# Biases of the first FFN's experts: gathered per token and added by VectorE, or added by TensorE products

## The chip, the cores and the metric

The kernel runs on one core of a Trainium2 chip. The metric is device time in microseconds for one execution. Engines are named as in the profile: PE is TensorE, DVE is VectorE, ACT is ScalarE, POOL is GpSimd, SP issues DMAs.

## The reference, cut to what matters

Two layers over 512 tokens of 128 features (`x`), with an adjacency matrix of 512 x 512. Each layer is an attention block and a mixture of experts, with a residual around both. The change touches the first layer's mixture:

```
x = x + gnn0(layernorm(x), adj)
# first FFN (E = 8 experts, hidden 512, input layernorm(x))
H      = gelu(xf @ W1 + b1)                    # 512 x 512, the same hidden rows for all experts
probs  = softmax(H @ Wg + bg)                  # 512 x 8
assign = argmax(probs)
for e in range(8):
    y   = H @ Wd[e] + bd[e]                    # bd: 8 x 128, the biases
    out = out + where(assign == e, probs[:, e] * y, 0)
x = x + out
x = x + gnn1(layernorm(x), adj)                # cosine attention
x = x + ffn1(layernorm(x))                     # top 2 of 8 experts
```

Each token takes the output of one expert, weighted with its probability. The bias of that expert is weighted in the same way.

## The kernel before

The 512 tokens are four tiles of 128 (t = 0 to 3), in two halves (hf). Products of float32 numbers are made of a high part in a reduced format and a low part (the rest): high by high, high by low and low by high, three products for one. So weights and activations are split, by ScalarE and GpSimd for the weights (`split`, `high_part`), by ScalarE and VectorE for the hidden rows (`hidden_first`, `hidden_low`, line 977). Every engine has its own program in an order written by hand; the engines meet at semaphores (`S[...]`), and an engine that waits holds all that stands behind in its program.

In the first FFN all eight experts are computed for all tokens. For a tile, four experts (a `half`) of 128 features make one PSUM bank of 512 columns. The products of a tile (`experts_by_part` for tiles 0 and 2, `experts_tile` for 1 and 3, `last_experts` for the second half of tile 3, all through `mm`, line 1301) are summed in the bank. The sum begins with the biases: `expert_bias` multiplies a selector `sel` (128 x 128, ones in rows 0 and 32) with `bd_st`, whose row 0 has the high part and row 32 the low part of the eight biases, so that every token gets every expert's bias. In `last_experts` the same product is written in two halves of 256 columns. `bd_st` is made early: SP loads the biases broadcast over 64 partitions into the space of `part` (line 405), ScalarE casts them (line 703), GpSimd subtracts for the low part (line 524). `sel` is a part of the `late` constants, copied by a DMA of SP (line 412).

VectorE turns the bank into the output rows: `gate` is the probability at the chosen expert and 0 elsewhere, and `combine(t, half)` adds four experts' columns times their gate to `x2` (`add_expert`, line 1075), each sum waiting for the one before. Before that VectorE finds the top expert (`first_logits`, `first_tops`, which writes the expert's number to `topi` and signals `tops_read`) and the gates (`first_gates`, with `prec` = 1 / sum of exponentials, which is the probability of the chosen expert), in two calls: tiles 0 and 1, then 2 and 3.

TensorE's order around the change: tile 0 with the second half of the attention woven in, tile 1 with `rows_back(1)` (transposes, line 1452) and the second half's hidden rows, tile 2 with `features_back(0)` and `features_back(1)` (transposes of the finished `x2`, line 1610) and the second logits, tile 3 with `keys_queries` and `keys_back` (line 1639, transposes of normalised keys of the next layer's attention), then `features_back(3)`. `features_back(t)` needs `combine(t, 1)` done.

`keys_back(t)` needs this chain: `keys_queries(t)` on TensorE, `lengths(t)` on ScalarE, `bound(t)` on VectorE (line 1098), `norms(t)` on GpSimd (the power -1/2, line 471), `keys_normed(t)` on ScalarE (line 754). GpSimd's program there, in order: split of chunk 13, `power("ln2b")`, wait for the normalised rows, splits 14 to 20 (lines 463 and 464, two halves each), `power("f0")` (line 452), splits 21 and 22, `power("f1")`, `norms(0)`, split 23, `norms(1)`. The plain DMAs that GpSimd issues itself are early ones that stack keys (line 332).

## Time and profile before

| | us |
|---|---|
| median of 3 runs | 154.18 |
| lowest and highest | 153.84, 154.86 |
| the profiled execution, device time | 153.97 |
| its span, first to last instruction | 152.2 |

TensorE is busy 143.4 us of the span, VectorE 113.9, ScalarE 94.2, GpSimd 88.5. The first FFN fills about 50 to 88 us, the second layer's attention goes to about 98 us, the second FFN from 102 us to the end. The span is read with the device time beside it: 1.8 us lie around it.

### The profile page before, as it was taken

How to read it: one execution, taken by the hardware profiler on the slowest of the kernel's cores; microseconds unless marked ns; L12 is line 12 of the kernel's file. 1: busy time of each engine (PE TensorE's matmuls, PEld its weight loads, DVE VectorE, ACT ScalarE, POOL GpSimd, SP SyncE). 2: the span in 40 equal slices, each digit the busy share in tenths (PEclk: the TensorE clock that was granted, in tenths of full speed). 3: DMA queues.
4: the chain of work that ended last, by engine and by line, in shares of the span. 5: the costliest groups of instructions: out<-in, count | busy, mean ns of one | idle time of the engine just before them, and what ended most of it. 6: DMA issues, size and time to landing. Idle time of an engine off the chain costs nothing.

```text
span 152.2 us, 2663 instructions
## 1 busy us (share of the span) xinstructions
PE 143.4 (94%) x846; PEld 107.8 (71%) x846; DVE 113.9 (75%) x327; ACT 94.2 (62%) x189; POOL 88.5 (58%) x124
## 2 busy tenths in 40 slices
PE   7698899999999999999899999989999999999991
PEld 2246576557786678887678987767878888888880
DVE  3779899768564269669978972625996999999973
ACT  3267769358689976179334367659895865775600
POOL 8779999999987999799477452350000033033030
PEclk9999999999999999999999999999999999999998
DMA  4997748992001776000000000000002690000002
GB/s 163 335 277 197 164 94 277 328 298 76 4 2 22 267 249 227 0 0 0 2 4 0 0 0 4 0 0 0 0 6 72 184 277 26 0 0 0 4 0 69
DMA packets 8093, 13.81 MB, mean 91 GB/s; under 512 B 1224, under 2 KB 2248, under 8 KB 8016
## 3 DMA queue, kind: packets, MB, share of 16 engines
q1 hardware_dynamic: 7392, 13.06, 28.1%
q0 software_dynamic: 288, 0.30, 0.9%
q10 hardware_dynamic: 400, 0.30, 0.7%
q8 instruction: 7, 0.11, 0.3%
q14 instruction: 6, 0.05, 0.1%
HBM read 11.86 MB, written 0.28 MB: 80 GB/s over the span
## 4 chain that ended last, share of the span: by engine, by line
PE 70%; DVE 15%; issue 5%; DMA 4%; ACT 2%; POOL 1%; POOLq 1%; DVEq 0%; SPq 0%
PE ps L1301 65%; DMA q_st<-h_lo 2%; DVE x L1075 2%; DMA x_sb<-in_x 2%; DVE w_hi L1212 1%; DVE ps L928 1%; PE ps L1367 1%; POOL root L452 1%; DVE part L1248 1%; ACT big L836 1%; POOLq L120 1%; DVE h_lo L977 1%; DVE x L1257 1%; DVE h_lo L1212 1%; DVE xn L896 1%
## 5 line engine op out<-in xcount | busy, mean ns | idle before, releaser
L486 POOL TENSOR_TENSOR o_sb<-o_sb,part 128x512 f32<-128x512 f32 x5 | 6.9, 1382 | 38.1 <-DVE part L1248 32.5
L928 DVE CUSTOM_DVE_ANT_0 ps<-ps,mask 128x512 f32<-128x512 f32 x32 | 22.1, 702 | 5.0 <-PE ps L1301 4.8
L836 ACT ACTIVATE big<-ps,early_sb 128x512 f32<-128x512 f32 x32 | 20.7, 682 | 8.1 <-PE ps L1301 8.1
L616 ACT ACTIVATE big<-ps 128x1024 f32<-128x1024 f32 x16 | 16.4, 1027 | 6.3 <-PE ps L1301 6.0
L1301 PE MATMUL ps<-q_st,k_st 128*128 128x256 f32 x64 | 18.3, 374 | 0.0
L1301 PE MATMUL ps<-k_st,q_st 96*128 96x512 f32 x32 | 14.2, 454 | 1.5 <-DVE mx L928 1.1
L1301 PE MATMUL ps<-maskT,identb 128*128 128x512 bf16 (+3 forms) x42 | 15.0, 357 | 0.0
L1301 PE MATMUL ps<-w_hi,h_hi 128*128 128x512 f32 (+1 forms) x36 | 14.1, 392 | 0.0
L1301 PE MATMUL ps<-w_lo,h_hi 128*128 128x512 f32 (+1 forms) x36 | 13.2, 368 | 0.0
L1212 DVE TENSOR_TENSOR h_lo<-big,h_hi 128x512 fp32r<-128x512 f32 x16 | 12.5, 811 | 0.9 <-ACT h_hi L844 0.6
L1301 PEld LDWEIGHTS ps<-q_st,k_st 128*128 128x128 f32 x64 | 12.5, 195 | 0.9
L1212 DVE TENSOR_TENSOR w_hi<-big,w_hi 128x512 fp32r<-128x512 f32 x16 | 12.4, 810 | 0.5 <-ACT w_hi L844 0.2
L1301 PE MATMUL ps<-w_hi,h_lo 128*128 128x512 f32 (+1 forms) x36 | 12.0, 374 | 0.5 <-DVE h_lo L977 0.5
L1075 DVE SCALAR_TENSOR_TENSOR x<-ps,gate,x 128x128 f32<-128x128 f32 x32 | 11.2, 350 | 1.0
L452 POOL TENSOR_TENSOR root<-base,minus_half 128x1 f32<-128x1 f32 (+2 forms) x10 | 6.4, 650 | 9.2 <-DVE base L1180 5.3
L463 POOL TENSOR_TENSOR w_lo<-w_raw,w_hi 128x256 fp32r<-128x256 f32 x12 | 8.9, 742 | 1.0
L464 POOL TENSOR_TENSOR w_lo<-w_raw,w_hi 128x256 fp32r<-128x256 f32 x12 | 9.0, 750 | 0.0
L1301 PEld LDWEIGHTS ps<-k_st,q_st 96*128 96x128 f32 x32 | 5.9, 188 | 4.3 <-issue 2.0
L1301 PEld LDWEIGHTS ps<-w_hi,h_lo 128*128 128x128 f32 x36 | 6.6, 188 | 2.0 <-DVE h_lo L977 0.9
L1301 PE MATMUL ps<-big,v_sb 128*32 128x256 f32 x128 | 7.9, 383 | 0.0
L495 POOL TENSOR_SCALAR mask<-adj_sb 128x512 bf16<-128x512 int32 x4 | 7.7, 1929 | 0.3
L460 POOL TENSOR_SCALAR w_hi<-w_raw 128x512 fp32r<-128x512 f32 x12 | 7.9, 655 | 0.0
(261 smaller groups left out, 392.1 us busy)
## 6 DMA issues: line engine op xcount, KB each, us to landing
w_raw<-in_chunks SPq DMA_DIRECT2D x12, 256.0 KB, 6.4
w_raw<-w_rows SPq DMA_DIRECT2D x8, 256.0 KB, 4.5
adj_sb<-in_adj SPq DMA_DIRECT2D x4, 256.0 KB, 5.0
k_raw<-in_chunks SPq DMA_DIRECT2D x4, 256.0 KB, 3.4
big<-in_chunks SPq DMA_DIRECT2D x4, 256.0 KB, 3.6
late_sb<-in_late SPq DMA_DIRECT2D x1, 540.5 KB, 5.7
q_raw<-in_chunks SPq DMA_DIRECT2D x2, 256.0 KB, 5.4
early_sb<-in_early SPq DMA_DIRECT2D x1, 387.0 KB, 3.9
```

Source lines behind the costliest of these rows:

```text
L452: nc.gpsimd.tensor_tensor(root[:, a:b], base[:, a:b], minus_half[:, 0:b - a], ALU.pow)\
L460: then(nc.gpsimd.tensor_scalar(hi, raw, 1.0, 0.0, ALU.mult, ALU.add))
L463: nc.gpsimd.tensor_tensor(lo[:, half_cols(0)], raw[:, half_cols(0)], hi[:, half_cols(0)], ALU.subtract)
L464: nc.gpsimd.tensor_tensor(lo[:, half_cols(1)], raw[:, half_cols(1)], hi[:, half_cols(1)], ALU.subtract)\
L486: nc.gpsimd.tensor_tensor(acc[:, :], acc[:, :], part[:, e % 2, :], ALU.add).then_inc(S["acc_made"], 1)
L495: nc.gpsimd.tensor_scalar(mask[:, t, :], adj_sb[:, t, :], 0.0, MASKED, ALU.is_equal, ALU.mult)\
L616: nc.scalar.activation(big[:, 2 * h:2 * h + 2, :], ps[:, b:b + 2, :], ACT.Exp, scale=DH ** -0.5)\
L836: nc.scalar.activation(whole[:, c, :], ps[:, (c + 1) % 4, :], ACT.Gelu, bias=e_("fb1", i, E * KT)).then_inc(S["h_act"], 1)
L928: nc.vector.tensor_tensor_reduce(out=ps[:, n % 2, :], in0=ps[:, n % 2, :], in1=mask[:, t, :], scale=1.0, scalar=-3e38, op0=ALU.add, op1=AL ...
L1075: return nc.vector.scalar_tensor_tensor(out=x2[:, t, :], in0=ps[:, bank, i * D:(i + 1) * D], scalar=gate[:, t, e:e + 1], in1=(x1 if e == 0 ...
L1212: nc.vector.tensor_tensor(low[:, c, :], whole[:, c, :], high[:, c, :], ALU.subtract)\
L1301: return nc.tensor.matmul(out_, lhsT, rhs, start=start, stop=stop, skip_group_check=True)
```

## The change

The selector, `bd_st`, its DMA, its cast, its subtraction and its memset go, and with them the products `expert_bias` and the two halves in `last_experts`; the first product of each bank now starts the sum. In their place the biases stay in DRAM as 8 rows of 128, and GpSimd issues four gathers, one for each tile (`bias_rows`): each of the 128 tokens of a tile gets the row that `topi` names, into `bd_row`. VectorE adds it, times `prec`, with one more instruction for each tile (`add_bias`), at the places in `BIASED`: after `combine` (0, 1), (1, 0), (2, 1) and (3, 0). `bias_rows(0)` stands behind the split of chunk 14, `bias_rows(1)` between `norms(0)` and the split of chunk 23.

```diff
-N_LATE = _place(LATE, [("wo", D), ("w1", HID), ("wg0", KT * E), ("wkq", 2 * D), ("wg1", E), ("b2T", E), ("sum8", E), ("bg0", 1),
-                       ("sel", P)])
+N_LATE = _place(LATE, [("wo", D), ("w1", HID), ("wg0", KT * E), ("wkq", 2 * D), ("wg1", E), ("b2T", E), ("sum8", E), ("bg0", 1)])
...
+BIASED = [(0, 1), (1, 0), (2, 1), (3, 0)]
...
-        bd_st = sb("bd_st", [P, E * D], F32R)
+        bd_row = sb("bd_row", [P, T, D])
...
-            sp.dma_start(bd_sb, bd.partition_broadcast(2 * BLOCK)).then_inc(S["ld_bd"], 16)
...
-            sp.wait_ge(S["ld_late"], 16)
-            sp.dma_start(sel[:, :].bitcast(F32), l_("sel")).then_inc(S["sel_made"], 16)
...
-            low = slice(BLOCK, 2 * BLOCK)
-            pool.wait_ge(S["bd_hi"], 1)
-            pool.wait_ge(S["xbo_made"], 1)
-            nc.gpsimd.tensor_tensor(bd_st[low, :], bd_sb[low, :], bd_st[low, :], ALU.subtract)\
-                .then_inc(S["bd_made"], 1)
-            pool.wait_ge(S["bd_made"], 1)
...
             pool.wait_ge(S["ln2"], 4)
-            for c in range(14, 21):
+            split(14)
+
+            def bias_rows(hf):
+
+                pool.wait_ge(S["tops_read"], hf + 1)
+                for t in (2 * hf, 2 * hf + 1):
+                    nc.gpsimd.indirect_dma_start(
+                        out=bd_row[:, t, :], out_offset=None, in_=bd,
+                        in_offset=bass.IndirectOffsetOnAxis(ap=topi[:, t, 0:1], axis=0)).then_inc(bias_there[t], 16)
+
+            bias_rows(0)
+            for c in range(15, 21):
                 split(c)
             power("f0")
             split(21)
             split(22)
             power("f1")
             norms(0)
+            bias_rows(1)
             split(23)
             norms(1)
...
-                if k == 4:
-                    act.wait_ge(S["ld_bd"], 16)
-                    nc.scalar.copy(bd_st[0:2 * BLOCK, :], bd_sb).then_inc(S["bd_hi"], 1)
...
-            nc.vector.memset(bd_st[2 * BLOCK:P, :].bitcast(F32), 0.0).then_inc(S["zeroed_w"], 1)
...
+            def add_bias(t):
+                dve.wait_ge(bias_there[t], 16)
+                return nc.vector.scalar_tensor_tensor(out=x2[:, t, :], in0=bd_row[:, t, :], scalar=prec[:, t:t + 1],
+                                                      in1=x2[:, t, :], op0=ALU.mult, op1=ALU.add)
+
             def combine(t, half):
...
+                if (t, half) in BIASED:
+                    then(ins)
+                    ins = add_bias(t)
                 ins.then_inc(S["combined"], 1)
...
-            def expert_bias(t, half):
-                mm(ps[:, TILE_BANK[t] + half, :], sel[:, :], bd_st[:, half * EH * D:(half + 1) * EH * D], True, False)
...
-                mm(ps[:, bank, front], sel[:, :], bd_st[:, EH * D + 2 * P * i:EH * D + 2 * P * (i + 1)], True, False)
...
-        "bd": g["L0_ffn_bd"].reshape(-1),
+        "bd": g["L0_ffn_bd"],
```

On GpSimd, behind `power("f1")`, the program before has the first roots (`rs`), the two halves of split 23 (`w_v_53` is the low part of chunk 23's weights) and the second roots:

```order
L452 TENSOR_TENSOR root<-base,minus_half 128x1
L471 TENSOR_TENSOR rs<-rs,minus_half 128x2
L463 TENSOR_TENSOR w_v_53<-v_sb,w_v_53 128x256
L464 TENSOR_TENSOR w_v_53<-v_sb,w_v_53 128x256
L471 TENSOR_TENSOR rs<-rs,minus_half 128x2
```

and the program after:

```order
L448 TENSOR_TENSOR root<-base,minus_half 128x1
L467 TENSOR_TENSOR rs<-rs,minus_half 128x2
L536 DMA bd_row<-in_bd,topi 128x128 x2
L459 TENSOR_TENSOR w_v_53<-v_sb,w_v_53 128x256
L460 TENSOR_TENSOR w_v_53<-v_sb,w_v_53 128x256
L467 TENSOR_TENSOR rs<-rs,minus_half 128x2
```

The two gathers of tiles 2 and 3 now stand between the first roots and the split, and the second roots have both behind them in the queue.

On VectorE, from the second half of tile 2's sums to the third bound, before:

```order
L1075 SCALAR_TENSOR_TENSOR x2<-ps,gate,x2 128x128 x4
L877 BN_STATS stats<-x2 128x6
L886 BN_AGGR mv<-stats 128x2
L889 TENSOR_SCALAR base<-mv 128x1
L1075 SCALAR_TENSOR_TENSOR x2<-ps,gate,x1 128x128
L1075 SCALAR_TENSOR_TENSOR x2<-ps,gate,x2 128x128 x5
L896 TENSOR_SCALAR f_sb<-x2,mv,root 128x128 x2
L1075 SCALAR_TENSOR_TENSOR x2<-ps,gate,x2 128x128 x2
L1098 SCALAR_TENSOR_TENSOR rs<-base,ss 128x2
```

and after:

```order
L1072 SCALAR_TENSOR_TENSOR x2<-ps,gate,x2 128x128 x4
L1078 SCALAR_TENSOR_TENSOR x2<-bd_row,prec,x2 128x128
L875 BN_STATS stats<-x2 128x6
L884 BN_AGGR mv<-stats 128x2
L887 TENSOR_SCALAR base<-mv 128x1
L1072 SCALAR_TENSOR_TENSOR x2<-ps,gate,x1 128x128
L1072 SCALAR_TENSOR_TENSOR x2<-ps,gate,x2 128x128 x3
L1078 SCALAR_TENSOR_TENSOR x2<-bd_row,prec,x2 128x128
L1072 SCALAR_TENSOR_TENSOR x2<-ps,gate,x2 128x128 x2
L894 TENSOR_SCALAR f_sb<-x2,mv,root 128x128 x2
L1072 SCALAR_TENSOR_TENSOR x2<-ps,gate,x2 128x128 x2
L1103 SCALAR_TENSOR_TENSOR rs<-base,ss 128x2
```

Each of the two tiles has one sum more, before its statistics or between its two halves. On TensorE the programs differ in the nine products `ps<-bd_st,sel` alone.

## Rows read from the trace of the kernel before

**Rows 1.** The page, chain that ended last, share of the span by engine.
```profile
PE 70%; DVE 15%; issue 5%; DMA 4%; ACT 2%; POOL 1%; POOLq 1%; DVEq 0%; SPq 0%
```
**Rows 2.** Stretches: us, busy PE, PEld, DVE, ACT, POOL (instructions), clock, DMA share, GB/s.
```profile
20.00:50.00 30.00, 29.59 (x234) 20.44 (x236) 21.28 (x70) 21.87 (x31) 27.62 (x40) 1.00 0.46 139
...
80.00:88.00 8.00, 8.00 (x54) 7.21 (x53) 7.26 (x28) 3.10 (x16) 4.61 (x7) 1.00 0.00 0
```
**Rows 3.** The chain in order of time, 64 to 100 us: start, us, what.
```profile
65.24 0.23 PE ps L1452 x2
...
72.14 1.32 DVE h_lo L977
...
73.50 0.73 PE ps L1301 x2
```
**Rows 4.** TensorE's timeline: start, us, line, operation, count, idle before.
```profile
62.80 0.39 PE L1301 MATMUL ps<-bd_st,sel 128*128 128x512 f32 x1
63.03 0.39 PE L1301 MATMUL ps<-w_hi,h_hi 128*128 128x512 f32 x1
...
78.55 0.27 PE L1610 MATMUL ps<-early_sb,x 128*128 128x128 f32 x1
...
84.44 0.28 PE L1639 MATMUL ps<-early_sb,big 128*128 128x128 f32 x1
...
88.67 0.27 PE L1610 MATMUL ps<-early_sb,x 128*128 128x128 f32 x1
```
**Rows 5.** VectorE: the low parts (ns, min/median/max), then its timeline.
```profile
L977 DVE TENSOR_TENSOR h_lo<-part,h_hi x8: 408/425/1308, 52.1 to 74.0; 128x256 fp32r<-128x256 f32 x8
```
```profile
72.14 2.31 DVE L977 TENSOR_TENSOR h_lo<-part,h_hi 128x256 fp32r<-128x256 f32 x4
...
74.98 3.04 DVE L1075 SCALAR_TENSOR_TENSOR x<-ps,gate,x 128x128 f32<-128x128 f32 x8
...
82.78 1.50 DVE L1075 SCALAR_TENSOR_TENSOR x<-ps,gate,x 128x128 f32<-128x128 f32 x4
...
87.77 0.74 DVE L1075 SCALAR_TENSOR_TENSOR x<-ps,gate,x 128x128 f32<-128x128 f32 x2
```
**Rows 6.** GpSimd: its plain DMAs (ns, min/median/max), then its timeline.
```profile
L332 POOL DMA_DIRECT2D k_st<-h_hi x6: 484/486/764, 11.3 to 14.0; - x6
```
```profile
63.35 0.73 POOL L463 TENSOR_TENSOR k_st<-k_raw,k_st 128x256 fp32r<-128x256 f32 x1 [0.72 <-DVE xn L896]
...
72.42 0.74 POOL L464 TENSOR_TENSOR w_big<-big,w_big 128x256 fp32r<-128x256 f32 x1
75.14 0.55 POOL L452 TENSOR_TENSOR root<-base,minus_half 128x1 f32<-128x1 f32 x1 [1.97 <-DVE base L889]
...
80.62 0.70 POOL L471 TENSOR_TENSOR rs<-rs,minus_half 128x2 f32<-128x2 f32 x1 [1.24 <-DVE rs L1098]
81.28 0.75 POOL L463 TENSOR_TENSOR w_v<-v_sb,w_v 128x256 fp32r<-128x256 f32 x1
81.98 0.75 POOL L464 TENSOR_TENSOR w_v<-v_sb,w_v 128x256 fp32r<-128x256 f32 x1
82.95 0.70 POOL L471 TENSOR_TENSOR rs<-rs,minus_half 128x2 f32<-128x2 f32 x1 [0.22 <-DVE rs L1098]
```
**Rows 7.** What makes and uses the biases: ns (min/median/max), first and last start.
```profile
L1301 PE MATMUL ps<-bd_st,sel x9: 277/390/504, 53.9 to 85.4; 128*128 128x512 f32 x7, 128*128 128x256 f32 x2
...
L703 ACT CAST bd_st<-part x1: 1048/1048/1048, 36.8 to 36.8; 64x1024 fp32r<-64x1024 f32 x1
L524 POOL TENSOR_TENSOR bd_st<-part,bd_st x1: 2362/2362/2362, 43.8 to 43.8; 32x1024 fp32r<-32x1024 f32 x1
```
**Rows 8.** DMA: GpSimd's queue (packets, MB, share), its issues (KB, us to landing).
```profile
q0 software_dynamic: 288, 0.30, 0.9%
...
k_st<-h_hi POOLq DMA_DIRECT2D x6, 32.0 KB, 2.4
```
**Rows 9.** ScalarE's timeline: the second scaling of keys.
```profile
83.68 0.37 ACT L754 ACTIVATE big<-ps,rs 128x128 f32<-128x128 f32 x1 [0.29 <-POOL rs L471]
```

More of the change, by code:

```diff
@@ L154, in build @@
         identb = sb("identb", [P, P], BF16)
-        sel = sb("sel", [P, P], F32R)
         msgT = sb("msgT", [P, N])
@@ L185, in build @@
         part = sb("part", [P, 2, N])
-        bd_sb = part[0:2 * BLOCK, :, :].rearrange("p a b -> p (a b)")
         idle = sb("idle", [P, P], BF16)
@@ L271, in build @@
         names = """ld_x ld_base ld_all ld_keys ld_wv ld_late ld_rows ld_ones ones_made ones_first st_out mask_made msg_made identb_made
-            sel_made ln1 ln2 ln4 fr pr_mm pr_hi pr_lo v_mm v_made v_biased xT1_tr xT1 mt_tr mt_made sa
+            ln1 ln2 ln4 fr pr_mm pr_hi pr_lo v_mm v_made v_biased xT1_tr xT1 mt_tr mt_made sa
             rowmax negm_made nm_tr nm_in sb_mm exp1 pv1 o_copied o_tr o_normed at_tr at_copied op_mm x1_made
@@ L278, in build @@
             part_made acc_made fin_tr out_made power_in power_out split w1_made chain_v pool_chain
-            zeroed zeroed_k zeroed_w wg_made wg1_made bd_hi bd_made ld_bd lg1_copied lg1_tr
+            zeroed zeroed_k zeroed_w wg_made wg1_made lg1_copied lg1_tr
             fs_made centred x3_ss x3_whole lg0_copied lg0_tr warmed w_hi_a xbo_made centre_made wkq_mm wkq_made
@@ L289, in build @@
         w_rows = nc.dram_tensor("w_rows", (E, N), F32, kind="Internal").ap()
+        bias_there = [sem(f"bias_there{t}") for t in range(T)]
         ld_chunks = [sem(f"ld_chunks{i}") for i in range(len(LOADS))]
@@ L708, in _ @@
             nc.scalar.activation(warm[:, :], warm[:, :], ACT.Gelu).then_inc(S["warmed"], 1)
-            act.wait_ge(S["bd_made"], 1)
             hidden_first(0, 0)
@@ L1542, in experts_tile @@
                         break
-                    expert_bias(t, half)
                     for k in range(KT):
@@ L1546, in experts_tile @@
                         last = three_terms(ps[:, bank, :], h_hi[:, k, tok(t)], h_lo[:, k, tok(t)],
-                                           w_hi[:, c, :], w_lo[:, c, :], False, k == KT - 1)
+                                           w_hi[:, c, :], w_lo[:, c, :], k == 0, k == KT - 1)
                         if k == KT - 1:
@@ L1564, in last_experts @@
                     last = three_terms(ps[:, bank, front], h_hi[:, k, tok(t)], h_lo[:, k, tok(t)],
-                                       w_hi[:, c, cols], w_lo[:, c, cols], False, k == KT - 1)
+                                       w_hi[:, c, cols], w_lo[:, c, cols], k == 0, k == KT - 1)
                     if k == KT - 1:
@@ L1576, in experts_by_part @@
                     pe.wait_ge(S["split"], WD_CHUNKS)
-                    pe.wait_ge(S["sel_made"], 16)
-                    pe.wait_ge(S["bd_made"], 1)
                     pe.wait_ge(S["exp1"], 2 * STEPS)
@@ L1581, in experts_by_part @@
                     pe.wait_ge(S["h0_act"], 2 * KT)
-                for half in range(2):
-                    expert_bias(t, half)
                 def low(k):
@@ L1594, in experts_by_part @@
                     for half in range(2):
-                        for w in (w_hi, w_lo):
-                            mm(ps[:, bank + half, :], h_hi[:, k, tok(t)], w[:, 2 * k + half, :], False, False)
+                        mm(ps[:, bank + half, :], h_hi[:, k, tok(t)], w_hi[:, 2 * k + half, :], k == 0, False)
+                        mm(ps[:, bank + half, :], h_hi[:, k, tok(t)], w_lo[:, 2 * k + half, :], False, False)
                     if k:
@@ L1862, in _layout @@
     bv[:, ONES_COL] = 1.0
-    sel = np.zeros((P, P), f)
-    sel[0] = sel[BLOCK] = 1.0
     sum8 = np.zeros((P, E), f)
@@ L1895, in _layout @@
         "bg0": bg0,
-        "sel": sel,
     }
```

## The prediction

> **What bounds the kernel now.** I read the page first, then the chain that ended last, then the stretches, then the timelines of the four engines around the first FFN. The page gives a chain that is mostly TensorE [rows 1], so at first sight every product taken away is worth its time. The stretches make this narrower: from 80 to 88 us TensorE has no idle time at all, and VectorE is busy 7.26 of the 8.00 us [rows 2]. Both engines are nearly full there, and the change takes work from one and gives it to the other. The chain shows where the path crosses over. It leaves TensorE at 65.47 us, runs through ScalarE and VectorE (the turned rows, the gates, eight sums of the first tile, the first low part of the hidden rows), and is back on TensorE at 73.50 us [rows 3]. From there on TensorE issues without a hole up to 88.67 us, where it turns the rows of tile 3 [rows 4]. VectorE ends the sum that this needs at 88.51 us [rows 5], only 0.16 us earlier. So behind 73.50 us there is no slack for added VectorE work beyond about 0.1 us. A third engine matters: GpSimd takes the reciprocal roots of the key and query lengths (line 471), ScalarE scales the keys with them, and TensorE turns those keys in the middle of tile 3's products, at 84.44 us [rows 4, 6].
>
> **What the change removes.** Nine products with the selector, seven of 512 columns and two of 256 [rows 7], worth eight whole ones. One takes 0.23 us of TensorE's issue (62.80 to 63.03 us [rows 4]), a half one 0.12, together 1.84 us. Where they stand decides what they return. Three lie before the transposes at 65.24 us: 0.69 us, all on the path. One more of tile 1 and two of tile 2 lie before 73.50 us, where TensorE waits for VectorE anyway: nothing. One and two halves lie behind: 0.23 + 0.12 before the transpose at 84.44 us and 0.12 after it. GpSimd's low part of the biases (2.36 us) and ScalarE's cast (1.05 us) [rows 7] return nothing: GpSimd waits for VectorE's normalised rows at 63.35 us in any case (0.72 us idle [rows 6]), and ScalarE's cast (36.8 to 37.9 us) lies in a stretch in which TensorE is busy 29.59 of 30.00 us [rows 2]. The two DMAs, the smaller late block and a memset at the start free nothing that was waited for; cost zero.
>
> **What it adds.** Four sums on VectorE, one per tile. Eight like them take 3.04 us [rows 5], 0.38 each. And four gathers on GpSimd, two in front of the split of chunk 15 and two between the first roots and the split of chunk 23.
>
> **Up to the second set of gates.** VectorE starts on the turned rows 0.69 us earlier, then has one more sum: its low parts start 0.31 us earlier (72.14 to 71.83). It has one more sum in tile 1, so it comes 0.07 us late to the end of tile 1. TensorE needed that sum at 78.55 us [rows 4]; VectorE's eight sums of tile 1 end at 74.98 + 3.04 = 78.02 us [rows 5], so with 0.04 us for the semaphore TensorE can go on at 78.13 us: 0.42 us earlier, if its first low part comes early enough. That part took 1.31 of the 2.31 us of four [rows 3, 5], in which it lay beside GpSimd's split of 72.42 us and ended just after it [rows 6]; the other seven of the kernel took 0.41 us and up, half of the eight under 0.43 [rows 5], and the first four of them lay beside splits too. After the change the splits run on behind the gathers. I take the sum of the four as before and the first as shorter, which gives a gain G of 0.4 us at this place. Bounds: 1.2 us if none is held up (0.42 us and three of 0.33, as the last three of the four took, 1.4 us together), and minus 0.6 us if GpSimd holds them up by 1 us in all beyond now.
>
> The Trainium skill (SBUF — State Buffer, the practical consequences of the port assignment) says that a VectorE instruction with two SBUF inputs contends with a GpSimd instruction that reads SBUF. The 1.31 us agrees. By that rule the added sums, which have both inputs in SBUF, and all four low parts could be held up by the postponed splits, and with G at its lower end of minus 0.6 us the sum below would be 1.0 us higher.
>
> **What a gather costs GpSimd.** The trace has no gather. The nearest row is GpSimd's plain DMA of 16 partitions: 484 ns, its first 764 [rows 6], with 288 packets for nine DMAs, 32 each [rows 8]. That is the lower end, D = 0.48 us. I read the 32 as a row and a closing packet on each of 16 engines; a gather of 128 rows is then 16 x 9 = 144 packets. If all of the 484 ns grew with packets, D = 2.18 us. The cheap row is one kind of instruction with part of its time fixed and no reading of indices, so I take D = 1.2 us, a little under the middle. It is an estimate, and both ends stay in the range.
>
> **The wait that it makes.** GpSimd comes to the first roots at: 63.35 + 9.77 us of splits 14 to 20 (ending 73.12), + 0.55 (power f0) + 2.80 (two splits, whose halves begin 0.70 apart [rows 6]) + 0.55 (power f1) + 2D = 77.02 + 2D = 79.42 us. VectorE's bound for them comes at 80.62 - 0.4 = 80.22 us, so the first two gathers cost nothing up to D = 1.6. Then in the queue: roots until 80.88, two gathers until 83.28, split 23 until 84.68, and only then the roots of tile 1, which began at 82.95 us before. ScalarE scales the keys 0.73 us after their start (82.95 to 83.68), needs 0.37 us [rows 9], and TensorE can turn them at 84.68 + 0.73 + 0.37 + 0.06 = 85.84 us. TensorE itself arrives at 84.44 - 0.4 - 0.35 = 83.69 us, so it stands for about 2.1 us with the rest of its queue behind it. From there to the transpose of tile 3's rows it needs 88.67 - 84.44 - 0.12 = 4.11 us: 89.95 against 88.67 us, **1.28 us late**. In D that is 2D - 1.12, and above D = 1.6, where GpSimd is also late for the first roots, 4D - 4.3.
>
> VectorE's own queue is less late: 88.51 - 0.4 + 0.76 + 0.04 = 88.91 us, 0.24 us late. Its third sum waits for a row that lands 1.9 us after the issue ends (2.4 us to landing, 0.48 of it issue [rows 6, 8]): 80.88 + 1.2 + 1.9 = 83.98 us, against VectorE's arrival at 84.28 - 0.4 = 83.88 (82.78 + 1.50 [rows 5]). That wait is 0.1 us, and behind it stand only VectorE's own sums. The fourth row is in time. So the delay is the larger of 0.24 us and 2D - 1.12.
>
> Behind 88.67 us the path goes through the last tile's product, lengths, roots and keys, each of which waits for the one before on another engine, so I count the delay through unchanged. The sum against the profiled execution is 153.97 + 1.28 = 155.25 us. The median of the runs shown is 154.18, 0.21 above that execution, which makes 155.4 us.
>
> **The rivals.**
> First, the gather is dear, and GpSimd's queue decides by far more. From D = 1.33 us the loss is over 1.54 us, which is 1% and about what a measurement of this kernel tells from no change. At D = 1.8 it is 2.9 us (157.1), at 2.18 4.4 us (158.6). For it speaks that eight times as many rows are named, and indices are read first; against it, that 0.48 us is all that a plain one takes. A first gather that has more to fetch adds to this: the first plain DMA took 0.28 us more than the others. The Trainium skill (GPSIMD Engine Reference, wrapper-ucode dispatch) puts the first call of freshly loaded code at some 6 us; by that the first gather would make it about 160 us, but no run here shows it, and the sum goes without it.
> Second, the gather is cheap (D under 0.7), the roots are in time, and VectorE's 0.76 us against the 0.4 returned decide: plus 0.24 us, 154.4. With the low parts freed (G = 1.2) it is minus 0.56 us, 153.6. Same within 1%.
> Third, faster: TensorE alone is the bound as the page's chain says, the gathers are hidden and VectorE's sums fall into its gaps, and all nine products come out: minus 1.84 us, 152.3. For it speaks the share of TensorE in the chain; against it, the 0.16 us of slack before 88.67 us and the wait at 73.50 us.
>
> **How the numbers follow.** The forecast (keys of tile 1 late behind two gathers and a split, 0.5 to 1.5 us lost) has a chance of 0.42, and is within 1% as long as D stays under 1.33. The dear gather has 0.31, the cheap one 0.17, the faster case 0.10. Slower by over 1%: 0.31 and a little of the forecast, 0.34. Faster by over 1%: 0.09. Within: 0.57. The range goes from 153.4 us (cheap gather, G high) to 157.5 us (D near 1.9); beyond it lie the whole faster case and the dearest gathers.
>
> **What would show it.** Right: two gather rows of 1.0 to 1.4 us each on GpSimd at about 81 us, the second roots starting near 84.7 us instead of 82.95, a TensorE gap of about 2 us before the second transpose of scaled keys, released by ScalarE, and an equal shift of all that follows. The last stretch, from 102 us of the old trace, has unchanged length. Step by step: the transposes of 65.24 us 0.7 us earlier; VectorE's sums with biases 0.3 to 0.4 us each; no VectorE wait for the first two rows. Wrong: a gap of TensorE under 0.5 us there (cheap gather), VectorE standing for a gathered row longer than 0.5 us, or the first pair of gathers making the first roots late.

## The result, and the profile after

The kernel after takes 159.61 us (median of 4 runs, 159.12 to 160.39) against 154.12 us (153.84 to 154.86) for the kernel before: a ratio of 1.035, 95% interval 1.0315 to 1.0394. The forecast was 155.4 us with a range of 153.4 to 157.5; the time lies above the range. (The ratios here and below leave disturbed runs out, so they are not always those of the medians.) The profiled execution of after took 159.35 us, with a span of 157.5 us.

The page's chain by engine, and a stretch of the kernel after that was read before:

```profile
PE 66%; DVE 18%; issue 4%; POOL 4%; ACT 3%; DMA 2%; POOLq 1%; DVEq 0%; ACTq 0%
```
```profile
80.00:88.00 8.00, 6.37 (x24) 5.18 (x25) 6.61 (x29) 1.89 (x9) 4.29 (x6) 0.79 0.05 16
```

Against [rows 1, 2], TensorE has lost four points of the chain and GpSimd and VectorE have won six. The stretch from 80 to 88 us, in which TensorE had no idle time, now has 1.63 us of it and a granted clock of 0.79. TensorE's timeline of after says where it stands still (start, us, line, operation, idle before and who ended it):

```profile
64.61 0.38 PE L1457 MATMUL ps<-early_sb,xn 128*128 128x128 f32 x2
...
72.72 0.73 PE L1306 MATMUL ps<-w_hi,h_lo 128*128 128x512 f32 x2 [0.79 <-DVE h_lo L974]
...
81.64 0.33 PE L1606 MATMUL ps<-early_sb,x 128*128 128x128 f32 x1 [3.70 <-DVE x L1072]
...
89.55 0.33 PE L1635 MATMUL ps<-early_sb,big 128*128 128x128 f32 x1 [0.53 <-ACT big L752]
...
93.72 0.27 PE L1606 MATMUL ps<-early_sb,x 128*128 128x128 f32 x1
```

The reader is to compare the third, fourth and fifth row with 78.55, 84.44 and 88.67 us [rows 4]: the transpose of tile 1's rows is 3.09 us late, that of the second scaled keys 5.11 us, that of tile 3's rows 5.05 us. The 5.05 us stay to the end (the span is 5.3 us longer). So 3.1 us are lost before 81.64 us, and 2.0 us between there and the keys. VectorE's timeline of after has the first loss:

```profile
71.34 0.47 DVE L1078 SCALAR_TENSOR_TENSOR x<-bd_row,prec,x 128x128 f32<-128x128 f32 x1
71.84 3.46 DVE L974 TENSOR_TENSOR h_lo<-part,h_hi 128x256 fp32r<-128x256 f32 x4
...
75.83 1.50 DVE L1072 SCALAR_TENSOR_TENSOR x<-ps,gate,x 128x128 f32<-128x128 f32 x4
77.36 2.67 DVE L1078 SCALAR_TENSOR_TENSOR x<-bd_row,prec,x 128x128 f32<-128x128 f32 x1
80.07 1.51 DVE L1072 SCALAR_TENSOR_TENSOR x<-ps,gate,x 128x128 f32<-128x128 f32 x4
...
86.36 0.74 DVE L1103 SCALAR_TENSOR_TENSOR rs<-base,ss 128x2 f32<-128x2 f32 x1 [0.54 <-ACT squares L741]
...
88.56 0.36 DVE L1078 SCALAR_TENSOR_TENSOR x<-bd_row,prec,x 128x128 f32<-128x128 f32 x1
...
91.11 0.35 DVE L1078 SCALAR_TENSOR_TENSOR x<-bd_row,prec,x 128x128 f32<-128x128 f32 x1
```

The four low parts take 3.46 us, against 2.31 [rows 5]. The bias sum of tile 1 takes 2.67 us, the same instruction of tiles 2 and 3 0.35 us. GpSimd's timeline of after shows what runs beside them:

```profile
64.97 1.12 POOL L536 DMA_INDIRECT bd_row<-in_bd,topi  x1 [0.17 <-issue]
66.40 0.97 POOL L536 DMA_INDIRECT bd_row<-in_bd,topi  x1 [0.30 <-issue]
67.40 0.75 POOL L459 TENSOR_TENSOR k_st<-k_raw,k_st 128x256 fp32r<-128x256 f32 x1
...
72.35 0.91 POOL L460 TENSOR_TENSOR q_st<-q_raw,q_st 128x256 fp32r<-128x256 f32 x1
73.23 0.91 POOL L459 TENSOR_TENSOR w_big<-big,w_big 128x256 fp32r<-128x256 f32 x1
...
77.11 0.73 POOL L459 TENSOR_TENSOR w_big<-big,w_big 128x256 fp32r<-128x256 f32 x1
77.81 0.71 POOL L460 TENSOR_TENSOR w_big<-big,w_big 128x256 fp32r<-128x256 f32 x1
78.49 0.71 POOL L459 TENSOR_TENSOR w_big<-big,w_big 128x256 fp32r<-128x256 f32 x1
79.17 0.71 POOL L460 TENSOR_TENSOR w_big<-big,w_big 128x256 fp32r<-128x256 f32 x1
...
83.77 0.70 POOL L467 TENSOR_TENSOR rs<-rs,minus_half 128x2 f32<-128x2 f32 x1 [0.82 <-DVE rs L1103]
84.65 1.04 POOL L536 DMA_INDIRECT bd_row<-in_bd,topi  x1 [0.17 <-issue]
85.99 0.96 POOL L536 DMA_INDIRECT bd_row<-in_bd,topi  x1 [0.30 <-issue]
...
88.37 0.72 POOL L467 TENSOR_TENSOR rs<-rs,minus_half 128x2 f32<-128x2 f32 x1
```

The first two gathers push the splits 2.6 us back, so that they run beside all four low parts; before, GpSimd paused at 73.1 us [rows 6], in the middle of them. The halves of the splits last 0.91 us there instead of 0.73, and a low part ends every 0.87 us, where three of the four before ended every 0.33 us: there is one low part for each half, and both are slower. At 77.36 us it is different. GpSimd's four halves keep their length (0.73 and three times 0.71 us), and VectorE's sum ends at 80.03 us, 0.15 us after the last of them.

The second loss is the one that the prediction described: the second roots start 4.60 us after the first (88.37 - 83.77), 2.33 us before [rows 6].

### The profile page after: what moved, and what is told of

Same layout as the page of the kernel before. It is cut to its first block, busy times and chain, and to the rows that moved or that the text cites. A ratio compares the mean times of both kernels' runs of the same rounds, so it can differ in the third digit from the quotient of the medians.

```text
span 157.5 us, 2650 instructions
## 1 busy us (share of the span) xinstructions
PE 144.6 (92%) x837; PEld 107.6 (68%) x837; DVE 117.8 (75%) x330; ACT 93.0 (59%) x188; POOL 91.1 (58%) x127
## 4 chain that ended last, share of the span: by engine, by line
PE 66%; DVE 18%; issue 4%; POOL 4%; ACT 3%; DMA 2%; POOLq 1%; DVEq 0%; ACTq 0%
PE ps L1306 61%; DVE x L1072 4%; DVE h_lo L974 2%; DVE x L1078 2%; DMA x_sb<-in_x 2%; DVE ps L925 2%; PE ps L1372 1%; POOL bd_row L536 1%; POOL root L448 1%; POOL rs L467 1%; ACT big L834 1%; POOLq L120 1%; DVE x L1262 1%; DVE stats L875 1%; PE ps L1342 1%
## 5 line engine op out<-in xcount | busy, mean ns | idle before, releaser
L1306 PE MATMUL ps<-w_hi,h_hi 128*128 128x512 f32 (+1 forms) x36 | 14.7, 408 | 0.0
L1306 PE MATMUL ps<-w_lo,h_hi 128*128 128x512 f32 (+1 forms) x36 | 13.7, 381 | 0.0
L1306 PE MATMUL ps<-w_hi,h_lo 128*128 128x512 f32 (+1 forms) x36 | 12.5, 387 | 0.8 <-DVE h_lo L974 0.8
L974 DVE TENSOR_TENSOR h_lo<-part,h_hi 128x256 fp32r<-128x256 f32 x8 | 5.6, 724 | 3.9 <-ACT h_hi L642 3.9
L1306 PEld LDWEIGHTS ps<-w_hi,h_hi 128*128 128x128 f32 x36 | 7.1, 198 | 1.9 <-issue 0.4
```

Source lines behind the costliest of these rows:

```text
L974: nc.vector.tensor_tensor(h_lo[:, c, half_cols(hf)], hidden0[:, c, :], h_hi[:, c, half_cols(hf)], ALU.subtract).then_inc(S["h0_lo"], 1)
L1306: return nc.tensor.matmul(out_, lhsT, rhs, start=start, stop=stop, skip_group_check=True)
```

## The experiments

In all of them the theories are about the 3.1 us before 81.64 us and the 2.0 us behind it. **Theory A**: VectorE's instructions with both inputs in SBUF (low parts, bias sums) are held by splits beside them, and this is the first loss. The rivals differ by run and are named there.

**The sum reads PSUM.** One input of each bias sum comes from a PSUM bank. The biases are left out, as numbers of the bank stand in their place; all gathers and waits remain.

```diff
-                return nc.vector.scalar_tensor_tensor(out=x2[:, t, :], in0=bd_row[:, t, :], scalar=prec[:, t:t + 1],
+                return nc.vector.scalar_tensor_tensor(out=x2[:, t, :], in0=ps[:, TILE_BANK[t], 0:D], scalar=prec[:, t:t + 1],
```

> The bias sum reads a PSUM bank instead of the gathered row, with the same waits, gathers and order, so the biases are left out of the result. Theory A (VectorE's sum with two SBUF inputs is held while GpSimd's splits run without a pause): the four sums take 0.35 to 0.40 us each instead of up to 2.68, TensorE's transpose of tile 1's rows comes at about 79.3 us instead of 81.64, the gap ahead of it shrinks from 3.7 to about 1.4 us, and the time falls by about 2.3 us to 157.3. Rival B (the sum waits for something else: a late row, a semaphore, the instruction itself): one sum still takes about 2.7 us and the time stays at 159.6.

Measured: 156.67 and 156.96 us at a mean granted clock of 0.998, and 159.47 and 159.54 us at 0.978 and 0.989. These are two levels, so no ratio is given; the trace is of the 156.67, and what the other two lost is in no trace. In VectorE's timeline:

```profile
71.25 3.54 DVE L974 TENSOR_TENSOR h_lo<-part,h_hi 128x256 fp32r<-128x256 f32 x4
...
76.86 0.35 DVE L1078 SCALAR_TENSOR_TENSOR x<-ps,prec,x 128x128 f32<-128x128 f32 x1
```

All four sums take 0.35 us, the one of tile 1 too, with GpSimd's halves running from 76.60 us on as they did in after. The low parts are as slow as before this edit. The transpose of tile 1's rows comes at 78.81 us instead of 81.64; 0.49 us of that is a trace that is ahead already at the transposes of 64.61 us, and 2.3 us are the sum. The second input in SBUF is what cost 2.3 us.

**Gathers alone.** The four bias sums are left out (and with them the biases); the gathers stay.

```diff
-BIASED = [(0, 1), (1, 0), (2, 1), (3, 0)]
+BIASED = []
```

> The four gathers stay where they are, the four sums are gone (the gathered rows are only waited for in the second FFN, and the biases are left out of the result). Theory A: tile 1's transpose comes near 78.6 us, the low parts still take 3 to 3.5 us for four because the splits run beside them, and what is left is the second roots' delay behind the gathers: keys of tile 1 about 1.9 us late, time about 156. Rival C (the gathers cost nothing and the sums all): 154 or below.

**Sums alone.** The gathers are gone; an early DMA of SP fills the rows, with expert 0's bias for every token, so the biases are wrong in this one.

```diff
+            for t in range(T):
+                sp.dma_start(bd_row[:, t, :], bd[0].partition_broadcast(P)).then_inc(bias_there[t], 16)
...
-            bias_rows(0)
...
-            bias_rows(1)
```

> The four sums stay, the gathers are gone from GpSimd: SP loads one bias row for all tokens early (so every token gets expert 0's bias, which is wrong for most). GpSimd's queue is as in the kernel before, less the low part of the biases. Theory A: the sum of tile 1 starts at about 76.5 us amid splits 21 and 22 and is held till they end, 1 to 2 us; time 155.5 to 156.5. The prediction's price of a sum (0.38 us each, nothing held): 153.8 to 154.4.

Measured: gathers alone 156.40 us, ratio 1.019 (1.0123 to 1.0252); sums alone 155.78 us, ratio 1.012 (1.006 to 1.018). TensorE's timeline with gathers alone:

```profile
78.17 0.33 PE L1608 MATMUL ps<-early_sb,x 128*128 128x128 f32 x1 [1.04 <-DVE x L1072]
...
86.05 0.33 PE L1637 MATMUL ps<-early_sb,big 128*128 128x128 f32 x1 [2.08 <-ACT big L752]
...
90.22 0.27 PE L1608 MATMUL ps<-early_sb,x 128*128 128x128 f32 x1
```

TensorE stands 2.08 us for the scaled keys, and the transpose of tile 3's rows is 1.55 us late. This is the wait that the gathers make, by itself. With sums alone there is no wait at the keys, and VectorE's own queue is late (0.73 us of TensorE's time before the transpose at 90.05 us). In its timelines of VectorE and then GpSimd:

```profile
71.44 1.85 DVE L1078 SCALAR_TENSOR_TENSOR x<-bd_row,prec,x 128x128 f32<-128x128 f32 x1
73.32 1.43 DVE L974 TENSOR_TENSOR h_lo<-part,h_hi 128x256 fp32r<-128x256 f32 x4
...
76.81 0.72 DVE L1078 SCALAR_TENSOR_TENSOR x<-bd_row,prec,x 128x128 f32<-128x128 f32 x1
```
```profile
72.41 0.73 POOL L462 TENSOR_TENSOR w_big<-big,w_big 128x256 fp32r<-128x256 f32 x1
```

Here the splits end at 73.14 us, and the sum of tile 0 is held until about then (1.85 us); the low parts, which now come in the pause behind the splits, take 1.43 us. The expectation had the long hold at tile 1's sum, which was let in after 0.4 us. Against the 154.21 us of the kernel before on the same chip the two parts alone cost 2.2 and 1.6 us, together 1.7 us less than the 5.5 us of the change. Each part had a hold without the other: the low parts took 3.24 us with gathers alone, a sum 1.85 us with sums alone. Only together do they have the 3.46 us and the 2.67 us behind each other, as the gathers push splits onto both.

**The second split behind the roots.** Rival K: the keys wait for split 23 as well, so moving it away gives 1.4 us back. Rival V: VectorE's queue is as late by itself, and nothing comes back.

```diff
             bias_rows(1)
-            split(23)
             norms(1)
+            split(23)
```

> The changed kernel with split 23 behind the second roots. If the late keys decide, as the prediction had it (theory K), the second roots start 1.4 us earlier and the time falls by 0.5 us or more, to 159.0 or below. If VectorE's queue is as late as the keys (theory V: 93.56 us for its last sum against 93.72 us for the transpose that needs it), the gap ahead of the second transpose of keys goes and the time falls by less than 0.3 us.

Measured: 160.95 us, ratio 1.041 (1.0345 to 1.0479); the trace is of the slowest of its four runs, 163.06 us. No wait of TensorE for keys is left, and it waits 0.51 us for VectorE's sum at the transpose of tile 3's rows instead. Nothing came back (the intervals of this kernel and of after overlap), as theory V has it. That VectorE's queue and the keys are equally late in after is read from after's own rows: tile 3's sum that the transpose at 93.72 us needs ends at 93.56 us. This run shows it less cleanly, as the moved split met the bias sum of tile 2, which took 0.91 us instead of 0.36.

**Splits moved late.** Splits 20 and 21 go behind the centred rows, 22 and 23 behind the last roots, in the kernel after and in the kernel before.

```diff
-            for c in range(15, 21):
+            for c in range(15, 20):
...
-            split(21)
-            split(22)
...
-            split(23)
...
+            split(20)
+            split(21)
             norms(2)
...
+            split(22)
+            split(23)
```

> The changed kernel with splits 20 and 21 moved behind GpSimd's centred rows and 22 and 23 behind the last roots, all still before the second FFN needs them. Theory A: GpSimd pauses at about 75 us, so the sum of tile 1 finds no splits and takes 0.35 to 0.4 us instead of 2.67; the second roots come 1.4 us earlier; what stays is the slower set of low parts (splits 15 to 19 still run beside them), the sums' 0.4 us each and the two gathers ahead of the second roots. Time 156.0 to 156.8. Rival B: the sum stays at 2.7 us, 159 or more.

> The kernel before with the same splits moved in the same way, and nothing else. Theory A: the first low part (1.31 us beside split 20) finds no split and takes 0.4 to 0.5 us, TensorE's wait of 0.48 us for it at 73.50 us goes, and the time falls by 0.3 to 0.5 us to about 153.7. Rival: the low part's length has another cause or the time comes back later, 154.2 as before.

Measured: after 159.39 us, ratio 1.030 (1.0248 to 1.0343); before 154.10 us, ratio 1.000 (0.9973 to 1.0023). The first expectation missed. The sum of tile 1 is free now (0.35 us), but the one of tile 3 met the moved splits. VectorE's and then GpSimd's timeline of after (the run of 160.43 us):

```profile
89.13 2.38 DVE L1079 SCALAR_TENSOR_TENSOR x<-bd_row,prec,x 128x128 f32<-128x128 f32 x1
```
```profile
88.57 0.72 POOL L459 TENSOR_TENSOR w_big<-big,w_big 128x256 fp32r<-128x256 f32 x1
...
90.65 0.72 POOL L460 TENSOR_TENSOR w_big<-big,w_big 128x256 fp32r<-128x256 f32 x1
```

The hold moved with the splits. In the kernel before the second expectation was right on the low parts (1.43 us), and 0.5 us was won at 78 us, but it was lost again where the moved splits met VectorE's scaling of the rows (two instructions in 1.32 us instead of 0.60), so that the rival's time came out. The scaling reads one tile and two numbers for each partition, so not only instructions with two tiles as inputs were slower beside splits.

**The gap filled.** TensorE's gap of 3.70 us in after is followed by a lower clock, as the stretches show (the third number from the right is the granted clock; 1.00 is 2.4 GHz, 0.50 is 1.2 GHz):

```profile
78.00:82.00 4.00, 0.36 (x2) 0.25 (x2) 3.79 (x7) 0.00 (x0) 1.89 (x3) 1.00 0.00 0
82.00:84.00 2.00, 2.00 (x9) 1.75 (x10) 1.60 (x14) 0.48 (x2) 0.78 (x2) 0.80 0.00 0
84.00:86.00 2.00, 2.00 (x7) 1.65 (x6) 1.65 (x6) 0.77 (x4) 1.52 (x3) 0.50 0.00 0
86.00:88.00 2.00, 2.00 (x9) 1.54 (x9) 1.57 (x4) 0.64 (x4) 1.99 (x3) 0.84 0.21 64
```

Either this costs time of its own, or it lies ahead of the wait for the keys and costs nothing. Fourteen products into an unused bank are put ahead of the transpose of tile 1's rows.

```diff
             def features_back(t):
+                if t == 1:
+                    pe.wait_ge(S["f_copied"], 1)
+                    keep_warm(14, 7)
```

> The changed kernel with 14 products of zeros (about 3.1 us) put on TensorE ahead of the transpose of tile 1's rows, in the gap of 3.7 us. They compute nothing that is used. Theory D (the gap also costs through TensorE's clock, which the slice behind it shows at half): the products at 84 us take 0.23 us each instead of 0.43, VectorE's wait of 0.54 us for the squares goes, and the time falls by 0.3 to 1.5 us. Rival E (the clock costs nothing, since the keys are later anyway): 159.3 to 160, as without them.

Measured: 159.78 us, ratio 1.035 (1.0308 to 1.0394). The trace is of the slowest of its four runs, 161.80 us. Up to 88 us its granted clock is 1.00 in all of these stretches, and TensorE comes to the keys earlier and waits 2.22 us for them instead of 0.53. Behind that wait the clock falls after all:

```profile
90.52 0.33 PE L1638 MATMUL ps<-early_sb,big 128*128 128x128 f32 x1 [2.22 <-ACT big L752]
```
```profile
92.00:94.00 2.00, 2.00 (x9) 1.91 (x9) 1.31 (x4) 0.00 (x0) 0.00 (x0) 0.50 0.00 0
```

So this trace alone does not settle it. The other three runs do: their mean granted clock is 0.998 or 0.999, against 0.975 to 0.989 in the four runs of after, and they take 159.18 to 160.27 us, against 159.12 to 160.39. The lower clock in front of the keys cost nothing that these runs show. (The run of 161.80 us, in which it fell behind the keys, had a mean of 0.987.)

**The quiet order.** All splits leave the places where VectorE has a two-input instruction on the path. In after: splits 15 to 17 ahead of the power f0, split 18 behind the first sums of tile 1, 19 to 21 behind the last roots, 22 and 23 later. In before: split 20 behind the power f0, 22 and 23 behind the last roots.

```diff
-            for c in range(15, 21):
+            for c in range(15, 18):
                 split(c)
             power("f0")
-            split(21)
-            split(22)
+            pool.wait_ge(S["combined"], 3)
+            split(18)
             power("f1")
...
-            split(23)
...
+            split(19)
+            split(20)
+            split(21)
...
+            split(22)
+            split(23)
```

> The kernel after, with GpSimd's splits taken out of every place where VectorE has a low part of the hidden rows or a bias sum on the path: only splits 15 to 17 before the power f0, split 18 behind the wait for the third half's sums, 19 to 21 behind the last roots, 22 and 23 at the end of the layer's start. All work is done. Theory A (VectorE's instructions with two SBUF inputs are held by splits that run back to back): all four bias sums take 0.35 to 0.4 us, the four low parts 1.4 to 1.7 us instead of 3.46, features_back(1) near 78.0 to 78.3 us, keys_back(1) late by a gather pair of 2.5 us less the absent split of 1.4 us, and the time is 153.8 to 155.0 us, within 1% of before. Rival P (the bias sums and gathers cost as much wherever the splits stand, as VectorE's queue is what bounds): the time stays at 156 us or more. Rival M (the hold moves again with the splits, as in the run with splits moved late): one of the bias sums or of the rows to be split takes over 1.3 us elsewhere and the time is 157 us or more.

> The kernel before, with split 20 behind the power f0 and splits 22 and 23 behind norms(3). It shows what the same care with splits is worth without the change. Theory A: the low parts of the hidden rows take 1.5 to 2.0 us of four instead of 2.31, features_back(1) is up to 0.5 us earlier, and the time is 153.6 to 154.0 us. Rival (as measured with the splits moved late: what is won before 78 us is lost again where the rows of tile 3 are made): 154.1 us, no difference.

Measured: after 153.67 us, ratio 0.995 (0.9919 to 0.9976); before 153.60 us, ratio 0.996 (0.9931 to 0.999). VectorE's and then TensorE's timeline of after in the quiet order:

```profile
71.49 0.43 DVE L1082 SCALAR_TENSOR_TENSOR x<-bd_row,prec,x 128x128 f32<-128x128 f32 x1
71.96 1.43 DVE L978 TENSOR_TENSOR h_lo<-part,h_hi 128x256 fp32r<-128x256 f32 x4
...
75.45 0.35 DVE L1082 SCALAR_TENSOR_TENSOR x<-bd_row,prec,x 128x128 f32<-128x128 f32 x1
```
```profile
77.50 0.27 PE L1610 MATMUL ps<-early_sb,x 128*128 128x128 f32 x1
...
83.95 0.33 PE L1639 MATMUL ps<-early_sb,big 128*128 128x128 f32 x1 [0.73 <-ACT big L756]
...
88.29 0.33 PE L1610 MATMUL ps<-early_sb,x 128*128 128x128 f32 x1
```

The instructions of both kernels after are the same, and 5.9 us lie between them. This settles theory A: the low parts are 2.03 us shorter (3.46 to 1.43) and the sum of tile 1 2.32 us, and the transpose of tile 1's rows comes 4.14 us earlier. It also says what the change is worth without its collision: the quiet after and the quiet before (153.67 and 153.60 us) cannot be told apart. In their traces after is 0.32 us ahead at the transpose of tile 1's rows (77.50 against 77.82 us) and 0.32 us behind at that of tile 3's (88.29 against 87.97 us), with 0.73 us of waiting for keys between.

**One or two splits beside the sum.** How long does a held sum wait? From the quiet after, split 18 comes at once (one split), or 18 and 19 (two). Theory T: until GpSimd's row of splits ends. Rival I: until the end of the running instruction.

```diff
-            pool.wait_ge(S["combined"], 3)
             split(18)
+            split(19)
```

> The kernel with the quiet order, in which split 18 no longer waits for the second tile's sums: its two halves come right behind the power f0, at about 74.65 and 75.33 us, and GpSimd then stands until the power f1. The bias sum of tile 1 comes at 75.45 us, inside the second half. Theory T (a held bias sum waits until GpSimd has no instruction with SBUF inputs left in its queue): it ends near 76.1 to 76.4 us and takes 0.65 to 0.95 us. Rival I (it waits for the instruction that runs only): the same, as the second half is the last. The time is 153.7 to 154.4 us by both. This kernel is the base of the next one.

> The same, with split 19 behind split 18 as well: four halves in a row, from about 74.65 to 77.45 us, and the bias sum of tile 1 comes at 75.45 us, inside the second of them. Theory T (held until the row of splits ends): the sum takes 2.0 to 2.4 us and ends near 77.5 us, and the time is about 1.4 us above that of the kernel with one split, 155.0 to 155.9 us. Rival I (held by the running instruction alone): the sum takes 0.65 to 0.95 us, as with one split, and the time is within 0.4 us of it. Rival S (the two take turns, as the low parts do): 0.7 to 1.2 us, with the halves of GpSimd longer than 0.73 us.

Measured: 154.00 and 153.98 us, both ratios 0.999 (0.9959 to 1.0015, and 0.9952 to 1.0022). With two splits, VectorE's and GpSimd's timeline:

```profile
75.32 0.75 DVE L1081 SCALAR_TENSOR_TENSOR x<-bd_row,prec,x 128x128 f32<-128x128 f32 x1
```
```profile
75.19 0.72 POOL L460 TENSOR_TENSOR q_st<-q_raw,q_st 128x256 fp32r<-128x256 f32 x1
75.89 0.79 POOL L459 TENSOR_TENSOR w_big<-big,w_big 128x256 fp32r<-128x256 f32 x1
```

Theory T fell for this kernel. The sum is let in at the end of one half, and the next half is longer by 0.07 us. Taking 0.35 us for the sum itself, it starts to work at 75.72 us, 0.53 us after the half's start.

**Later arrival of the sum.** What differed was when the sum comes within the running half: 0.25 us after its start in after (held 2.67), 0.13 us here. Theory O: this offset decides. Rival N: something else. First, 1, 2, 4 and 6 small memsets of VectorE ahead of the sum; then 1, 2 and 3, each waited for.

```diff
                     then(ins)
+                    for j in range(2 if t == 1 else 0):
+                        then(nc.vector.memset(pad[:, j:j + 1], 0.0))
                     ins = add_bias(t)
```

> The kernel with two splits beside the bias sum of tile 1, with one small memset on VectorE ahead of that sum, so that it comes about 0.07 us later in the running half of GpSimd's split (0.20 instead of 0.13 us after the half's start). Theory O (the offset in the running half decides: 0.17 us and less were let in at the next boundary, 0.25 to 0.41 us were not): this one lies between and takes either 0.7 us or 2.0 to 2.2 us, nothing between. Rival N (something else in the program decides, not the offset): 0.6 to 0.75 us.

> The same with two memsets, so the sum comes about 0.27 us after the half's start. Theory O: held through the remaining three halves, 2.0 to 2.2 us. Rival N: about 0.6 us, ending as before at 76.1 us.

> The same with four memsets, so the sum comes about 0.4 us after the half's start. Theory O: near the border again (0.41 us was held in the run with sums alone, 0.44 to 0.47 us took 0.47 us for tile 0 in the kernel after): either 1.8 to 2.0 us or about 0.5 us. Rival N: about 0.5 us.

> The same with six memsets, so the sum comes about 0.55 us after the half's start, as the held sum of tile 3 did in the run with the splits moved late. Theory O: 1.7 to 1.9 us, held through the two halves left after the running one. Rival N: 0.35 to 0.5 us.

> The kernel with two splits beside the bias sum of tile 1, in which the sum waits for one small memset by a semaphore, so that it comes 0.08 to 0.15 us later: 0.22 to 0.3 us after the start of GpSimd's running half, as in the kernel after (0.25 us). Theory O (the offset decides): held through the remaining three halves, 1.9 to 2.2 us. Rival N (something else in the program decides): 0.55 to 0.65 us, let in at the next boundary.

> The same with two memsets, each waited for: the sum comes 0.3 to 0.42 us after the half's start, as in the run with sums alone (0.41 us, held 1.85 us). Theory O: 1.7 to 2.1 us. Rival N: 0.45 to 0.55 us.

> The same with three memsets, each waited for: 0.4 to 0.58 us after the half's start. Theory O: about 0.45 us if it comes at 0.44 to 0.47 us, as the sum of tile 0 did in the kernel after, and 1.6 to 2.0 us if it comes later than 0.5 us. Rival N: 0.35 to 0.5 us at either.

The first four (153.94 to 154.32 us, one run each) did not move the sum: the memsets were done while it was already waiting, and it came 0.13 to 0.17 us after the half's start and took 0.71 to 0.75 us in all of them. They decide nothing. With waits (153.72, 154.13, 153.85 us) it came at offsets of 0.25, 0.37 and 0.50 us:

| offset in the half, us | sum, us | offset at which it starts to work (end less 0.35) |
|---|---|---|
| 0.13 (two splits beside) | 0.75 | 0.53 |
| 0.25 | 0.64 | 0.54 |
| 0.37 | 0.51 | 0.53 |
| 0.50 | 0.38 | 0.53 |

Theory O fell too: at 0.25 us, the offset of after, the sum is let in 0.53 us after the half's start like all the others. But elsewhere the same instruction waited through up to four halves. Five such cases are on record: 2.67 us in after, 2.66 and 2.68 in the runs with split 23 moved and with the gap filled, 2.38 with the splits moved late, 1.85 with sums alone. They have one thing in common: with 0.35 us for the sum itself, each starts to work 0.51 to 0.53 us after the start of the last half of the row. So theory T describes these five, and rival I the nine kernels of the last two experiments. What makes the difference stays open. The half of a split in which the sum comes does not decide it. Four of the five came in a first half, but the fifth (1.85 us) in a second, and the sum of tile 2 in the run with the gap filled came in a first half, 0.51 us after its start, and took 0.45 us. VectorE's and GpSimd's timeline there:

```profile
88.36 0.45 DVE L1078 SCALAR_TENSOR_TENSOR x<-bd_row,prec,x 128x128 f32<-128x128 f32 x1
```
```profile
87.85 0.73 POOL L459 TENSOR_TENSOR w_v<-v_sb,w_v 128x256 fp32r<-128x256 f32 x1
```

A sixth hold, of 0.91 us in the run with split 23 moved, had one half left to wait for. No run varied the half by itself.

## Why the prediction was wrong

**The step that failed is the gain G at the transpose of tile 1's rows**, the term for what the postponed splits do to VectorE. It was put at plus 0.4 us with a lower bound of minus 0.6, "if GpSimd holds them up by 1 us in all beyond now". It measured minus 3.1 us: 1.15 at the low parts, 2.29 at one bias sum, 0.09 at the other, less the 0.42 returned. Put into the prediction's own sum in place of plus 0.4, it gives 158.8 us against the 159.35 of the profiled execution. The mechanism was named, and even that the splits run on behind the gathers; the size was not worked out. The rows to do it with were there: a low part beside a split took 1.31 us against 0.33 to 0.42 alone [rows 3, 5], so four could lose over 3 us and not 1, and nothing bounded what a 0.38 us sum could lose. The added sums were priced from eight sums that read PSUM [rows 5], which splits don't hold (0.35 us at 76.86 us when the bias sum read PSUM too). Those were the wrong rows to price them from.

The prediction weighed the rule of the Trainium skill (SBUF — State Buffer, the practical consequences of the port assignment) by which two-input instructions contend with GpSimd's reads, and gave it 1.0 us. The runs bear the rule out and not that price. The same section says, of the modes that take both ports, that the first to issue has the pair "for the whole instruction". By that a hold ends within one half of 0.73 us, as it did in the nine kernels of the last two experiments; the five holds of 1.85 to 2.68 us ran into three or four halves, the one in which the sum came counted.

**The gather's cost D = 1.2 us came out right, by luck**: a gather takes 1.04 and 0.96 us of GpSimd with 0.17 and 0.30 us of issue, 2.49 us for two, 1.24 each. The reasoning by packets was wrong: four gathers brought the queue from 288 to 416 packets, 32 each like the plain DMAs and not 144. D was taken near the middle of a range whose upper end rested on those 144.

**The wait that it makes was right where it stood alone.** The forecast had the second roots 4.46 us behind the first (measured 4.60), TensorE standing 2.1 us (2.08 with gathers alone, 2.09 when the sum read PSUM), and the stretch from the transpose of tile 1's rows to that of tile 3's 1.68 us longer than before (1.28 + 0.4); with gathers alone it is 1.93, in after 1.96. TensorE stands 0.53 us only in after, since at the lower clock it needs 7.38 us from the transpose of tile 1's rows to the keys, against 5.80 with gathers alone. The median with gathers alone is 156.40 us, 1.0 above the forecast, though its low parts are held as well (3.24 us).

**Smaller steps.** The transposes of 65.24 us came 0.46 us earlier, not 0.69. The sums of tiles 2 and 3 took 0.36 and 0.35 us without a wait for their rows. VectorE's queue was called 0.24 us late; between the second logits and tile 3's last sum it grew by some 1.9 us: two sums (0.76), a wait of 0.54 us for ScalarE's squares behind TensorE's slow products, and the second bound, 0.74 instead of 0.16 us, in the middle of the gather at 85.99 us. The delay did go through unchanged behind 88.67 us (5.05 us there, 5.3 in the span).

**The rivals.** The dear gather would have given the right sign by the wrong cause. The one that was missing is theory A as a case of its own: gathers that cost GpSimd little, but push its row of splits onto VectorE's two-input instructions. The chance of 0.34 for slower was too low, because the lower bound of G was taken as somewhat more of the hold that the trace of before shows, without counting the instructions that the splits would newly meet.

## What to carry to other kernels

When an edit delays a row of GpSimd instructions, list every VectorE instruction with both inputs in SBUF that the row will newly stand beside, and price each by a row of the trace in which such an instruction was held, not by the free ones; a single one may wait for as long as the row lasts, as five did here. Moving such work off TensorE (a sum that read PSUM becomes one that reads SBUF) changes who can hold it. And before judging a change by its time, look whether it lost in a collision that the order of the queue can undo: here all of the loss could be (159.61 to 153.67 us), and no gain was left over against the kernel before in a quiet order of its own (153.60).

## What the runs showed of the hardware

- A sum (128x128, both inputs in SBUF) of 0.35 us waited up to 2.3 us beside back-to-back GpSimd halves which kept their 0.71 us, and in other kernels was let in after at most 0.4 us. The low parts (128x256) and the halves both slowed in after: one low part every 0.87 us, and GpSimd's halves 0.91.
- VectorE's comparison of 128x16 with both inputs in SBUF (`oh`, line 1031) took 0.68 us inside the second gather of after, and 0.19 us at its next call.
- A gather of 128 rows of 512 bytes took 1.24 us of GpSimd's queue and 32 packets. The DMA rows of after:

```profile
q0 software_dynamic: 416, 0.56, 1.6%
...
bd_row<-in_bd,topi POOLq DMA_INDIRECT x4, 2.6
```

- It took 2.6 us to landing at the median, close to the 2.4 us of the plain ones [rows 8]. Its first call took 1.12 us, the others 0.96 to 1.04: no cost of some 6 us shows there, which the prediction set beside its sum from the Trainium skill (GPSIMD Engine Reference, wrapper-ucode dispatch).
- After 3.70 us without work TensorE's granted clock fell from 1.00 to 0.50, that is from 2.4 to 1.2 GHz, and was back at 1.00 from 88 us on. With the gap filled by products it did not fall there, but fell to 0.50 at 92 to 94 us, behind the wait of 2.22 us; behind a wait of 2.09 us in the run in which the sum read PSUM it stayed at 1.00.
